# Graph attention on TensorE: values held in both column halves of the array, turned probabilities moving 256 columns at a time

## The edit

`weigh` now takes four units (a half head) at a time. The values (128 x 64) are the weights, placed in the left or the right 64 columns of the array, and the turned probabilities move, 256 columns in a matmul: the first two blocks of source nodes go through the left half of the array, the last two through the right half. The result is turned: it is copied by ScalarE (`turned_out`), turned back by two transposes (`turn_back`), and divided by VectorE per half head (`nodes_out`). The weighing stands in every second step of TensorE's program, half of it at a time. The logits have three buffers and the product by the counts is written over them; `prob_t` holds four units and has two buffers. The load of the next layer's weights waits for the stored queries and keys, VectorE and ScalarE wait once for such stores ahead of the stage, and three semaphores of an early stage are merged into one.

```diff
-        logit = rows(64, 2, N)
-        prob = rows(164, 2, N)
-        prob_t = rows(180, 2, N)
+        logit = [at(kb, 4) for kb in (64, 164, 168)]
+        prob_t = [[rows(kb, KD, 4 * P) for kb in kbs] for kbs in ((48, 56), (180, 68))]
+        att_t = rows(188, 2, 2 * P)
...
             def prob_out(u):
+                n, i = u // 4, u % 4
+                if n >= 2:
+                    act.wait_ge(s_pv, n - 1)
                 for c in range(2):
                     act.wait_ge(s_tr, 2 * u + c + 1)
-                    if u >= 2:
-                        act.wait_ge(s_pv, u - 1)
-                    act.activation(prob_t[:, u % 2, c * 512:(c + 1) * 512], ps[:, 4 + c, :], ACT.Copy)\
-                       .then_inc(s_tout, 1)
+                    act.activation(prob_t[n % 2][c][:, :, i * P:(i + 1) * P],
+                                   ps[:, 4 + c, :].rearrange("p (b n) -> p b n", n=P), ACT.Copy).then_inc(s_tout, 1)
+
+            def turned_out(n):
+                act.wait_ge(s_pv, n + 1)
+                if n >= 2:
+                    act.wait_ge(att_mm, n - 1)
+                act.activation(att_t[:, n % 2, :], ps[:, 6 + n % 2, 0:2 * P], ACT.Copy).then_inc(att_out, 1)
             U = H * NB
             for u in range(U + 2):
                 if u < U:
                     exps(u)
                 if u >= 2:
                     prob_out(u - 2)
+                if u >= 9 and u % 4 == 1:
+                    turned_out(u // 4 - 2)
+            turned_out(U // 4 - 1)
...
-            def weigh(u):
-                h, i = u // NB, u % NB
-                if i == 0 and h >= 2:
-                    pe.wait_ge(s_att, h - 1)
-                for b in range(NB):
-                    if b % 4 == 0:
-                        pe.wait_ge(s_tout, 2 * u + 1 + b // 4)
-                    mm = pe.matmul(ps[:, 6 + h % 2, i * DH:(i + 1) * DH], prob_t[:, u % 2, b * P:(b + 1) * P],
-                                   v_s[:, b, h * DH:(h + 1) * DH], start=(b == 0), stop=(b == NB - 1))
-                mm.then_inc(s_pv, 1)
+            def weigh(n, c):
+                h = n // 2
+                if c == 0 and n >= 2:
+                    pe.wait_ge(s_att, n - 1)
+                pe.wait_ge(s_tout, 8 * n + 7 + c)
+                for b in range(4):
+                    for a in range(2):
+                        mm = pe.matmul(ps[a * DH:(a + 1) * DH, 6 + n % 2, 0:2 * P], v_s[:, 4 * c + b, h * DH:(h + 1) * DH],
+                                       prob_t[n % 2][c][:, b, a * 2 * P:(a + 1) * 2 * P], start=(c == 0 and b == 0),
+                                       stop=(c == 1 and b == 3))
+                if c == 1:
+                    mm.then_inc(s_pv, 1)
+
+            def turn_back(n):
+                pe.wait_ge(att_out, n + 1)
+                for g in range(2):
+                    mm = pe.transpose(ps[:, 6 + n % 2, (2 + g) * P:(3 + g) * P], att_t[:, n % 2, g * P:(g + 1) * P], ident[:])
+                mm.then_inc(att_mm, 1)
             U = H * NB
             for u in range(U + 3):
                 if u < U:
                     scores(u)
                 if 2 <= u < U + 2:
                     turn_probs(u - 2)
-                if u >= 3:
-                    weigh(u - 3)
+                if u >= 10 and u % 4 == 2:
+                    turn_back(u // 4 - 2)
+                if u >= 6 and u % 4 == 2:
+                    weigh(u // 4 - 1, 0)
+                if u >= 8 and u % 4 == 0:
+                    weigh(u // 4 - 2, 1)
+            weigh(U // 4 - 1, 1)
+            turn_back(U // 4 - 1)
...
             def lowest(u):
                 dve.wait_ge(s_mm, u + 1)
-                if u >= 2:
-                    dve.wait_ge(s_prob, u - 1)
+                if u >= 3:
+                    dve.wait_ge(s_tr, 2 * u - 4)
...
             def probs(u):
                 dve.wait_ge(s_exp, u + 1)
-                if u >= 2:
-                    dve.wait_ge(s_tr, 2 * u - 2)
-                dve.scalar_tensor_tensor(prob[:, u % 2, :], logit[:, u % 2, :], 1.0, cnt[:, u % NB, :], ALU.mult,
+                dve.scalar_tensor_tensor(logit[u % 3], logit[u % 3], 1.0, cnt[:, u % NB, :], ALU.mult,
                                          ALU.mult, accum_out=den[:, u:u + 1]).then_inc(s_prob, 1)
...
-                if u >= NB + 4 and (u - 4) % NB == 0:
-                    head_out((u - 4) // NB - 1)
-            head_out(H - 1)
+                if u >= 12 and u % 4 == 0:
+                    nodes_out(u // 4 - 3)
+            nodes_out(U // 4 - 2)
+            nodes_out(U // 4 - 1)
```

More of the change, by code:

```diff
@@ L273, in gnn_kernel @@
         s_ct = [sem(f"turned_counts_stored_{u}") for u in range(4)]
-        base_set, base_mm, hits_set, hits_sum, ends_set, ends_mm = (sem(n) for n in
-            ("base_set", "base_mm", "hits_set", "hits_sum", "ends_set", "ends_mm"))
+        base_set, hits_set, ends_set, plan_mm = (sem(n) for n in ("base_set", "hits_set", "ends_set", "plan_mm"))
         plan_set = sem("plan_set")
@@ L307, in gnn_kernel @@
         s_head = [sem(f"head_loaded_{n}") for n in range(2)]
-        s_mm, s_low, s_exp, s_prob, s_tr, s_tout, s_pv, s_att = (sem(n) for n in
-            ("score_mm", "low_set", "exp_set", "prob_set", "prob_tr", "prob_t_set", "pv_mm", "att_set"))
+        s_mm, s_low, s_exp, s_prob, s_tr, s_tout, s_pv, s_att, att_out, att_mm = (sem(n) for n in
+            ("score_mm", "low_set", "exp_set", "prob_set", "prob_tr", "prob_t_set", "pv_mm", "att_set", "att_out", "att_mm"))
         bet_mm, bet_out, l3_mm, l3_y = (sem(n) for n in ("bet_mm", "bet_out", "l3_mm", "l3_y"))
@@ L437, in _ @@
                 if h == 1:
+                    for u in range(4):
+                        sp.wait_ge(s_qk[u], 64)
                     sp.dma_start(wn_s, wn.rearrange("(k p) n -> p k n", p=P)).then_inc(s_wcn, 16)
@@ L727, in exps @@
                 act.wait_ge(s_low, u + 1)
-                act.activation(logit[:, u % 2, :], logit[:, u % 2, :], ACT.Exp, bias=low[:, u:u + 1], scale=-1.0)\
-                   .then_inc(s_exp, 1)
+                act.activation(logit[u % 3], logit[u % 3], ACT.Exp, bias=low[:, u:u + 1], scale=-1.0).then_inc(s_exp, 1)
             def prob_out(u):
+                n, i = u // 4, u % 4
+                if n >= 2:
+                    act.wait_ge(s_pv, n - 1)
                 for c in range(2):
                     act.wait_ge(s_tr, 2 * u + c + 1)
-                    if u >= 2:
-                        act.wait_ge(s_pv, u - 1)
-                    act.activation(prob_t[:, u % 2, c * 512:(c + 1) * 512], ps[:, 4 + c, :], ACT.Copy)\
-                       .then_inc(s_tout, 1)
+                    act.activation(prob_t[n % 2][c][:, :, i * P:(i + 1) * P],
[5 more added lines that the diff above has]
+                act.activation(att_t[:, n % 2, :], ps[:, 6 + n % 2, 0:2 * P], ACT.Copy).then_inc(att_out, 1)
             U = H * NB
+            act.wait_ge(s_qk[1], 64)
             for u in range(U + 2):
@@ L770, in _ @@
             pe.wait_ge(base_set, 1)
-            pe.matmul(ps[:, 7, 0:TILES], ones[0:1, :], dst_f[0:1, :], start=True, stop=True).then_inc(base_mm, 1)
+            pe.matmul(ps[:, 7, 0:TILES], ones[0:1, :], dst_f[0:1, :], start=True, stop=True).then_inc(plan_mm, 1)
             pe.wait_ge(const_set, 6)
@@ L787, in _ @@
             pe.wait_ge(hits_set, 6)
-            pe.matmul(ps[:, 7, 500:506], ones[:], hits[:], start=True, stop=True).then_inc(hits_sum, 1)
+            pe.matmul(ps[:, 7, 500:506], ones[:], hits[:], start=True, stop=True).then_inc(plan_mm, 1)
             pe.wait_ge(s_w0, 16)
@@ L793, in _ @@
             pe.wait_ge(ends_set, 1)
-            pe.transpose(ps[0:1, 7, 0:P], end_f[:, 0:1], ident[:]).then_inc(ends_mm, 1)
-            pe.wait_ge(ends_mm, 1)
+            pe.transpose(ps[0:1, 7, 0:P], end_f[:, 0:1], ident[:]).then_inc(plan_mm, 1)
+            pe.wait_ge(plan_mm, 3)
             pe.wait_ge(ends_set, 2)
@@ L1014, in turn_probs @@
                     mm = pe.transpose(ps[:, 4 + b // 4, (b % 4) * P:(b % 4 + 1) * P],
-                                      prob[:, u % 2, b * P:(b + 1) * P], ident[:])
+                                      logit[u % 3][:, b * P:(b + 1) * P], ident[:])
                     if b % 4 == 3:
                         mm.then_inc(s_tr, 1)
-            def weigh(u):
-                h, i = u // NB, u % NB
-                if i == 0 and h >= 2:
-                    pe.wait_ge(s_att, h - 1)
-                for b in range(NB):
-                    if b % 4 == 0:
-                        pe.wait_ge(s_tout, 2 * u + 1 + b // 4)
-                    mm = pe.matmul(ps[:, 6 + h % 2, i * DH:(i + 1) * DH], prob_t[:, u % 2, b * P:(b + 1) * P],
-                                   v_s[:, b, h * DH:(h + 1) * DH], start=(b == 0), stop=(b == NB - 1))
-                mm.then_inc(s_pv, 1)
+            def weigh(n, c):
[15 more added lines that the diff above has]
+                mm.then_inc(att_mm, 1)
             U = H * NB
@@ L1113, in _ @@
```

(38 more changed lines are left out.)

## The program it belongs to

```python
qkv = x @ W                                   # 512 -> 3*512
q, k, v = jnp.split(qkv, [Fqk, 2 * Fqk], axis=-1)
q = (q * scaling).reshape(n, H, Fh); k = k.reshape(n, H, Fh); v = v.reshape(n, H, Fhv)
aw = jnp.einsum('ehf,ehf->eh', q[src], k[dest])
m = jax.ops.segment_max(aw, src, num_segments=n)
e = jnp.exp(aw - m[src])
denom = jax.ops.segment_sum(e, src, num_segments=n)
alpha = e / denom[src]
out = jax.ops.segment_sum(alpha[:, :, None] * v[dest], src, num_segments=n)
```

## Where the time went without the edit

| what | value |
|---|---|
| time, median of 3 | 1195.57 us |
| the profiled execution: its own time, and its span | 1195.26 us, 1193.2 us |
| busy over the span: TensorE, VectorE, ScalarE, GpSimd | 89%, 64%, 51%, 30% |
| scores of the 64 units, first and last start | 859.7 and 1085.1 us |
| busy in 920 to 940 us: TensorE, VectorE, ScalarE | 20.00, 14.64, 11.17 us |
| granted TensorE clock in 920 to 940 us | 1.00 |
| last product of a head by the row sums, start | 1096.28 us |

### Its profile

How to read it: one execution, slowest core, us unless ns; L and a number is a source line. 1 busy time by engine, 2 the same in 40 slices (tenths; PEclk the granted TensorE clock), 3 DMA queues, 4 the chain that set the end, 5 groups by cost and what they waited for, 6 DMA issues and landing times.

```text
span 1193.2 us, 18669 instructions
## 1 busy us (share of the span) xinstructions
PE 1063.1 (89%) x5067; PEld 791.9 (66%) x5068; DVE 762.3 (64%) x1389; ACT 603.5 (51%) x931; POOL 362.2 (30%) x375
## 2 busy tenths in 40 slices
PE   7677599389999999999699999959999999997897
PEld 3223277267877777777575555548789999997786
DVE  5543285269988888889632636372267766766755
ACT  2233463089988989888300313153255565564330
POOL 1221110367777777777040101020030000002060
PEclk9666589789999999999799999979999999999899
DMA  6000241678888888887540000035552222201101
GB/s 247 1 1 1 80 178 71 237 250 259 261 258 263 261 259 261 259 260 235 212 178 1 1 0 1 7 116 193 126 142 54 54 54 54 54 1 75 68 19 53
DMA packets 62584, 152.19 MB, mean 128 GB/s; under 512 B 8241, under 2 KB 25393, under 8 KB 62257
## 3 DMA queue, kind: packets, MB, share of 16 engines
q1 hardware_dynamic: 41392, 82.08, 21.1%
q0 software_dynamic: 21120, 69.22, 18.7%
HBM read 130.30 MB, written 20.97 MB: 127 GB/s over the span
## 4 chain that ended last, share of the span: by engine, by line
PE 62%; POOL 16%; issue 9%; DVE 6%; ACT 4%; DMA 2%; SPq 2%; DVEq 0%; POOLq 0%; ACTq 0%
POOL arena L510 15%; PE ps L1026 9%; PE ps L958 7%; PE ps L323 5%; PE ps L325 5%; PE ps L324 5%; PE ps L1005 5%; PE ps L1014 5%; PE ps L814 3%; PE ps L879 3%; PE ps L783 3%; PE ps L952 3%; PE ps L894 2%; DMA arena<-in_attr_t_dram 1%; PE ps L1078 1%
## 5 line engine op out<-in xcount | busy, mean ns | idle before, releaser
L510 POOL DMA_INDIRECT arena<-messages_dram,src_i x264 | 253.9, 962 | 147.4 <-issue 137.6
L1344 DVE SCALAR_TENSOR_TENSOR msg_lo<-ps,msg_hi 128x1024 fp32r<-128x1024 f32 x132 | 161.2, 1221 | 10.3 <-ACT msg_hi L668 3.5
L659 ACT ACTIVATE ps<-arena 128x1024 f32<-128x1024 f32 x132 | 135.8, 1028 | 29.8 <-DMA arena<-messages_dram,src_i 18.5
L879 PE MATMUL ps<-w1e_hi,attr_hi 128*128 128x512 f32 x264 | 109.4, 414 | 29.7 <-ACT ps L659 28.1
L668 ACT ACTIVATE msg_hi<-ps 128x1024 fp32r<-128x1024 f32 x132 | 133.8, 1013 | 2.5 <-PE ps L879 2.4
L1446 DVE CUSTOM_DVE_ANT_0 arena<-ps,arena 128x1024 f32<-128x1024 f32 x64 | 78.3, 1224 | 84.1 <-PE ps L1005 84.0
L1026 PE MATMUL ps<-arena 128*128 128x64 f32 x1024 | 121.3, 272 | 0.0
L728 ACT ACTIVATE arena<-arena,low 128x1024 f32<-128x1024 f32 x64 | 73.4, 1149 | 91.6 <-DVE low L1446 91.6
L1026 PEld LDWEIGHTS ps<-arena 128*128 128x128 f32 x1024 | 119.3, 192 | 0.0
L894 PE MATMUL ps<-msg_hi,oh_edge 128*128 128x512 f32 x264 | 104.7, 397 | 2.4 <-DVE msg_lo L1344 1.6
L879 PE MATMUL ps<-w1e_hi,attr_lo 128*128 128x512 f32 x264 | 104.2, 395 | 0.0
(11 more groups left out here) (283 smaller groups left out, 1961.4 us busy)
## 6 DMA issues: line engine op xcount, KB each, us to landing
arena<-in_attr_t_dram SPq DMA_DIRECT2D x132, 128.0 KB, 4.0
queries_keys_dram<-stage SPq DMA_DIRECT2D x16, 512.0 KB, 2.8
k_h<-queries_keys_dram SPq DMA_DIRECT2D x16, 512.0 KB, 7.0
arena<-messages_dram,src_i POOLq DMA_INDIRECT x264, 4.1
counts_dram<-arena SPq DMA_DIRECT2D x1, 4096.0 KB, 12.9
turned_counts_dram<-arena SPq DMA_DIRECT2D x8, 512.0 KB, 2.6
arena<-counts_dram SPq DMA_DIRECT2D x1, 4096.0 KB, 14.4
q_h<-queries_keys_dram SPq DMA_DIRECT2D x16, 256.0 KB, 5.0
```

The source lines that it names most:

```text
L510: pool.indirect_dma_start(out=gath[:, u, j * D:(j + 1) * D], out_offset=None, in_=p_dram, in_offset=bass.IndirectOffsetOnAxis(ap=src_i[:, ...
L659: act.activation(pair(u), gath[:, u % SLOTS, :], ACT.Copy).then_inc(seeded, 1)
L879: mm = pe.matmul(half(u, j), a[:, u % PAIRS, of], w[:], start=False, stop=False, skip_group_check=True)
L1344: dve.scalar_tensor_tensor(msg_lo[:, u % PAIRS, :], pair(u), 0.0, msg_hi[:, u % PAIRS, :].bitcast(F32), ALU.max, ALU.subtract).then_inc(lo ...
```

## Measured

Change in run time: +0.29%.

The changed kernel takes 1198.53 us (median of 20 runs, 1195.3 to 1201.39), against 1194.94 us (1193.19 to 1197.15) for the kernel before, run as often. The ratio is 1.0029 with a 95% interval of 1.002 to 1.0037: slower by 0.2 to 0.4%.

The account below looks back on a forecast made before the run. TensorE was taken to bound attention before the change, a cross-engine loop after it: 7.26 us against 7.20 per two units, +2 us over 32 pairs, plus perhaps 1 us at the end, gives 1198 us, range 1184 to 1248.

Parts of the forecast that it names:

- TensorE bounds the stage before the change: Attention stage: TensorE sets the pace at 3.60 us a unit: 0.81 scores, 1.00 turning, 1.79 weighing.
- The two column halves overlap: Weighing in attention: both halves run at the same time, so two units take about 1.85 us instead of 3.58.
- A loop sets the pace: Attention, every two units: 4.28 scores to turning + 1.00 turning + 1.85 weighing + 0.13 turning back = 7.26 us against 7.20.
- expected steady loss of 2 us: Attention stage: the loop of 7.26 us against 7.20 adds 2 us over 32 pairs of units.
- The last units end perhaps 1 us later: End of the attention stage: the last units finish perhaps 1 us later, added to the loop's +2 us.
- Without overlap: Rival in the weighing: halves don't overlap, loop 8.87 us, over 50 us slower, about 1249 us; chance three in ten.
- The faster end: Attention loop: full overlap and a waited turning of 0.85 us give 7.0 us, about 1189 us; any faster outcome had 0.35.

## Review

### Why the prediction was right

The cause of the outcome: the change halves TensorE's weighing, but sets it, two units' worth at a time, in front of the scores that VectorE and ScalarE wait for, and a loop across three engines (scores, lowest, exponential, copy, turning, weighing, next scores) then takes as long as TensorE's own work took before. The weighing of two units fell from 3.58 to 1.88 us, and two units went from 7.19 us to 7.26 us on average (four from 14.37 to 14.53). TensorE idles for 30 of 170 us in the stage. The forecast was 1198 us and the median 1198.53 us.

- *TensorE bounds the stage before the change.* Right, but barely: it was busy for all of the stretch from 880 to 1050 us and waited for nothing, yet the loop was only 0.15 us shorter than TensorE's 7.19 us for two units, since each turning started 0.84 us after the start of the copy it needs, where 0.69 us is enough. One unit's weighing of 1.79 us stood in the loop then, and two units' weighing of 1.88 us stands in it now. So the saving of 1.7 us never reached the loop.
- *The two column halves overlap, and the weighing of two units takes about 1.85 us.* Right, 1.88 us. With the four matmuls of one half issued first and then those of the other, the same work took 2.79 us and the kernel 1228.24 us. The Trainium skill, "TensorEngine Tiling (Array Packing)", section "Tiling Modes", says that tiles of the array work independently and that going to another tiling mode drains the engine. The first agrees with the trace, where a matmul of each half starts every 0.216 us side by side; for the second the trace shows weight loads idle for 0.17 us going into half-array work and 0.39 us coming out of it, and no run shows whether that is the drain.
- *A loop sets the pace: turning, weighing, next scores, lowest, exponential, first copy, next turning, once every two units, 7.26 us.* Right, and shown from three sides. With half of the weighing in every step the kernel took 1173.08 us, though TensorE did the same matmuls and changed between whole and half array twice as often. With ScalarE's copies ahead of its exponential, and TensorE's program as in the changed kernel, it took 1180.35 us. With the weighing lengthened by 0.91 us, two units took 0.90 us more. The links add up each time: scores to turning (4.25 us, or 3.68 with the copies first), turning to weighing (1.02), the weighing (1.88, 1.01 in half portions, 2.79 with the left half first) and the turning back (0.11) make 7.26 us for the changed kernel, 6.39 with half portions, 6.69 with the copies first and 8.17 with the left half first; the averages over the units 9 to 63 were 7.27, 6.40, 6.69 and 8.17. The expected steady loss of 2 us over the stage was 2.12 us in the trace, over 54 of the 64 units.
- *The last units end perhaps 1 us later.* This term was mis-sized. The end, from the last lowest to the next layer norm, grew by 3.82 us, because TensorE, after an idle 2.21 us, did 16 instructions of weighing in 3.59 us at a granted clock of 0.50 (at the full clock 32 of them took 3.67 us), and because the last half head can be weighed only once its last unit is copied, 2.54 us after the start of the last turning in place of 0.88 us. What made up for it was not foreseen at all: the first nine units run 2.70 us faster, presumably because TensorE begins to weigh later (17.2 us after the first search for the lowest score, in place of 9.4); no run tests this by itself. The two together come to +1.1 us, so the sum was right with one term too small and its opposite left out. That they nearly cancelled was luck.
- *The rivals.* Without overlap the forecast was about 1249 us; the matmuls of one half issued ahead of those of the other, with less overlap, gave 1228.24 us, and the kernel as changed is far from both. The faster end, about 1189 us (full overlap, so 1.73 us of weighing, and 0.85 us for a turning that has waited: 7.0 us for two units), did not come: the weighing took 1.88 us, and such a turning starts 1.0 us before the weighing that follows it, 0.17 us of it the change to the half array.

### What to carry to other kernels

When work is taken off the engine that bounds a stage, follow one buffer round all engines and add up that loop as well: work of any engine that stands whole in one step, ahead of what the others wait for, counts in full there even if the engine is idle a moment later. Cutting the portion or turning round two operations on another engine can then be worth more than the saving itself: here the change alone lost 0.3%, and with its weighing in smaller portions the kernel was 1.9% faster than before. Read first how far that loop is behind: here it was 0.15 us in 7.19, and the busiest engine's share of 100% did not tell. To see whether an engine waits, compare its starts with those of what releases it; a busy share of 99% hid the wait in the faster kernel. Work that is gathered into larger units also leaves the start of a stage and comes back at its end, so count both.

### What the hardware showed

Matmuls of the two column halves in fp32 overlapped almost fully when issued by turns (16 instructions of 256 columns in 1.88 us, two starting every 0.216 us), and still in part when eight of one half were issued ahead of eight of the other (2.79 us, where 16 of them one after another at the same 0.216 us would make 3.46 us). After an idle 2.21 us at the end of the stage the granted clock stood at 0.50, the lower of its two levels (1.2 GHz), from 1092 to 1095 us; with the left half first the same idle 2.21 us was followed by 0.50 as well, from 1118 to 1120 us. With the weighing in smaller portions TensorE's longest idle time there was 1.20 us, with ScalarE's copies first 1.60 us, and the clock stayed at 1.00 in both.
